# Node stage of a graph-network kernel in two parts: the 160 gathered columns of all node tiles first, then the 192 skip columns

**Profile.** The page is one execution under the profiler, slowest core; times in us unless marked ns, Lnnn a source line. Parts: engine busy times, 40 slices in busy tenths (PEclk is TensorE's granted clock), DMA queues, the critical chain, the costliest instruction groups (busy, mean ns, idle before and its releaser), DMA issues.

```text
span 1436.8 us, 21679 instructions
## 1 busy us (share of the span) xinstructions
PE 949.4 (66%) x5666; PEld 805.0 (56%) x5666; DVE 889.9 (62%) x3687; ACT 437.1 (30%) x843; POOL 1078.8 (75%) x842
## 2 busy tenths in 40 slices
PE   8323886867867768867685675775867778679200
PEld 5212775756756657656574564665756667568100
DVE  7502876766756667677676565675756657568106
ACT  5101433423323333233332322332423233235100
POOL 1574887878877788888877878778888788887880
PEclk9755987887877877778777687787876778789655
DMA  9521455544545454455454544545455455555557
GB/s 336 145 73 37 77 102 99 77 105 76 102 77 98 79 98 80 101 77 103 78 100 77 100 77 78 96 78 100 79 103 77 86 95 80 100 77 86 54 52 265
DMA packets 118149, 139.45 MB, mean 97 GB/s; under 512 B 29761, under 2 KB 93761, under 8 KB 118081
## 3 DMA queue, kind: packets, MB, share of 16 engines
q0 software_dynamic: 79872, 75.03, 36.4%
q1 hardware_dynamic: 38208, 63.80, 13.8%
HBM read 86.10 MB, written 52.66 MB: 97 GB/s over the span
## 4 chain that ended last, share of the span: by engine, by line
POOL 29%; DMA 27%; issue 15%; PE 15%; another core or an unknown queue 6%; DVE 5%; ACT 1%; POOLq 0%; DVEq 0%; SPq 0%; ACTq 0%
DMA sums<-spare,add_idx 13%; DMA sums<-to_add,add_idx 13%; POOL sums L334 11%; POOL turn_space L316 8%; POOL rows L316 5%; PE o_ps L437 5%; POOL spare L316 5%; PE d_ps L452 2%; PE t_ps L421 2%; PE w_ps L405 2%; DVE products_space L709 1%; DVE products_space L680 1%; DMA spare<-sums 1%; PE hid_ps L387 0%
## 5 line engine op out<-in xcount | busy, mean ns | idle before, releaser
L437 PE MATMUL o_ps<-w,pT 128*128 128x96 f32 (+1 forms) x2496 | 396.3, 315 | 70.9 <-issue 36.0
L437 PEld LDWEIGHTS o_ps<-w,pT 128*128 128x128 f32 (+1 forms) x2496 | 373.3, 228 | 114.6 <-issue 83.2
L334 POOL DMA_INDIRECT sums<-to_add,add_idx x208 | 329.8, 1585 | 85.7 <-issue 62.4
L334 POOL DMA_INDIRECT sums<-spare,add_idx x208 | 329.3, 1583 | 71.4 <-issue 47.4
L452 PE MATMUL d_ps<-msg,same 128*128 128x192 f32 x832 | 210.8, 385 | 119.7 <-ACT to_add L555 46.3
L543 ACT ACTIVATE msg<-o_ps 128x448 f32<-128x448 f32 x208 | 113.4, 545 | 569.3 <-remote 286.4
L421 PE MATMUL t_ps<-w,products_space 128*128 128x128 f32 (+1 forms) x1248 | 224.5, 309 | 79.3 <-issue 48.2
L452 PEld LDWEIGHTS d_ps<-msg,same 128*128 128x128 f32 x832 | 164.2, 229 | 158.7 <-issue 138.9
L722 DVE TENSOR_TENSOR radial<-msg,rhat 128x192 f32<-128x192 f32 x208 | 73.4, 353 | 275.7 <-ACT msg L543 169.7
L534 ACT ACTIVATE pT<-t_ps 128x512 f32<-128x512 f32 (+1 forms) x312 | 185.4, 595 | 180.3 <-remote 93.1
L316 POOL DMA_INDIRECT turn_space<-node_table,to_idx x192 | 190.2, 990 | 58.5 <-issue 53.9
(11 more groups left out here) (86 smaller groups left out, 841.8 us busy)
## 6 DMA issues: line engine op xcount, KB each, us to landing
from_row<-nodes_row SPq DMA_DIRECT2D x52, 512.0 KB
ef<-edge_t SPq DMA_DIRECT2D x52, 256.0 KB
spare<-sums SPq DMA_DIRECT2D x9, 480.0 KB, 8.0
sums<-zeros SPq DMA_DIRECT2D x6, 672.0 KB, 8.8
sums<-to_add,add_idx POOLq DMA_INDIRECT x208
sums<-spare,add_idx POOLq DMA_INDIRECT x208
turn_space<-node_table,to_idx POOLq DMA_INDIRECT x192
sums<-spare SPq DMA_DIRECT2D x10, 240.0 KB
```

Source lines behind the costliest of these rows:

```text
L334: pool.indirect_dma_start(sums[t], bass.IndirectOffsetOnAxis(ap=add_idx[:, 2 * v + h, j:j + 1], axis=0), to_add[2 * v + h][:, j, :], None, ...
L437: ins = nc.tensor.matmul(o_ps[m][:, base + oc:base + oc + n], pT[c][u % 2][:, cols], w[0:ROWS[c], wc:wc + n], start=(q == 0 and c == 0), s ...
```

**Timings so far.**

- time, median of 3 runs: 1429.97 us (1428.16 to 1433.38)
- profiled execution, own time: 1438.69 us
- its span: 1436.8 us
- mean granted TensorE clock: 0.757
- GpSimd busy: 1078.8 us (75%)
- TensorE busy (matmuls): 949.4 us (66%)
- VectorE busy: 889.9 us (62%)
- ScalarE busy: 437.1 us (30%)
- chain of waits: GpSimd, DMA, issue, TensorE: 29%, 27%, 15%, 15%

**Reference program.**

```python
h = jnp.maximum(_layernorm(x, axis=-1), 0.0)
s = h[:, :64]; v = h[:, 64:].reshape(N, 32, 3)
skip_s = s @ W_skip0                                # 64 -> 96
skip_v = jnp.einsum('nmi,mk->nki', v, W_skip1)      # 96 columns
s = s @ W_nl0                                       # 64 -> 64
v = jnp.einsum('nmi,mk->nki', v, W_nl1)             # 96 columns
rhat = edge_attr / jnp.linalg.norm(edge_attr, axis=-1, keepdims=True)
w = relu(edge_feature @ W_fc1) @ W_fc2              # 224 weights an edge
xs, xv = s[dst], v[dst]                             # the gather of 160 columns
tp = concatenate([...products of w, xs, xv, sqrt(3) * rhat...])
agg = segment_sum(tp, src, num_segments=N) / 32     # the scatter
out_s = agg_s @ W_out_s + skip_s
out_v = einsum(agg_v, W_out_v) + skip_v
return x + concatenate([silu(out_s[:, :64]), sigmoid(out_s[:, 64:96]) * out_v])
```

**Patch.** The node stage handles tiles in pairs. A first pass makes only the 160 gathered columns of each tile and stores them as before (`node_rows`). A second pass on TensorE and ScalarE makes the 192 skip columns from the same transposed rows, which are then stored to the first table of sums in one piece for each five tiles. The copy of the transposed rows out of PSUM takes two tiles at once. GpSimd squares the edge vectors only once all nodes are centred; ScalarE's root of them and VectorE's work on them come after the first pass, and VectorE scales the weights ahead of that. The first scatter, rather than a gather, waits for the stores of the skip columns. The warm-up matmuls on the weights stay.

```diff
--- before.py
+++ after.py
+PAIRS = -(-NT // 2)
@@ -122,8 +123,9 @@
         x_sb = sb("x_sb", [P, NT, F])
         turn_space = sb("turn_space", [P, NT * F + NT * 2 * P])
         h_sb = turn_space[:, 0:NT * F].rearrange("p (t f) -> p t f", t=NT)
-        spare = sb("spare", [P, max(NT * (S + M + 3 * V), UNROLL * J * (G_END + M))])
-        node_out = spare[:, 0:NT * (S + M + 3 * V)].rearrange("p (t f) -> p t f", t=NT)
+        spare = sb("spare", [P, UNROLL * J * G_END + NT * M])
+        node_rows = spare[:, 0:NT * F].rearrange("p (t f) -> p t f", t=NT)
+        skip = spare[:, UNROLL * J * G_END:].rearrange("p (t m) -> p t m", t=NT)
         bn = sb("bn", [P, NT, 6])
         mean_var = sb("mean_var", [P, NT, 2])
         node_std = sb("node_std", [P, 5, NT])
...
@@ -258,12 +261,15 @@
 
             for c in range(STEPS):
                 sp.wait_ge(rows_ready, (c + 1) * CH)
-                sp.dma_start(table_d[:, step_of(c), :], node_out[:, step_of(c), SO:SO + F]).then_inc(table_out, 16)
+                sp.dma_start(table_d[:, step_of(c), :], node_rows[:, step_of(c), :]).then_inc(table_out, 16)
                 clear(2, ZERO_RUNS[c:c + 1])
-                sp.dma_start(sums_d[0][:, step_of(c), 0:SO], node_out[:, step_of(c), 0:SO]).then_inc(skip_out, 16)
-                sp.dma_start(sums_d[0][:, step_of(c), SO:M], node_out[:, step_of(c), SO + F:]).then_inc(skip_out, 16)
+            load_from(1, 1)
+            for c in range(STEPS):
+                sp.wait_ge(skip_ready, (c + 1) * CH)
+                sp.dma_start(sums_d[0][:, step_of(c), :], skip[:, step_of(c), :]).then_inc(skip_out, 16)
             for b in range(LOOP):
-                load_from(b + 1, (b + 1) % 2)
+                if b > 0:
+                    load_from(b + 1, (b + 1) % 2)
                 load_features(b + 2, b % 2)
             with sp.Fori(1, BLOCKS // LOOP - 1) as i:
                 for v in range(LOOP):
@@ -295,6 +301,7 @@
             nc.gpsimd.memset(zeros[:], 0.0).then_inc(zero_set, 1)
 
             pool.wait_ge(vec_in, 16)
+            pool.wait_ge(centered, STEPS)
             for i in range(3):
                 ins = nc.gpsimd.tensor_tensor(vlen[:, 2 + i, :], vec[:, :, i], vec[:, :, i], ALU.mult)
             ins.then_inc(sq_ready, 1)
@@ -310,8 +317,8 @@
                         pool.wait_ge(prod_ready, 4 * (b - ROWS_LOOP) + 2 * h + 2)
                     elif b == 0 and h == 0:
                         pool.wait_ge(table_out, 16 * STEPS)
-                    elif b == UNROLL // 2 and h == 0:
-                        pool.wait_ge(skip_out, 16 * 2 * STEPS)
+                    elif b == UNROLL and h == 0:
+                        pool.wait_ge(skip_ready, NT)
                     for j in range(J):
                         pool.indirect_dma_start(
                             rows[2 * v + h][:, j, SC:CR], None, table,
@@ -327,6 +334,8 @@
                         t = table_of(b, p)
                         if j % 2 == 0:
                             pool.wait_ge(sums_ready, 4 * b + 2 * h + 1 + j // 2)
+                        if b == 0 and p == 0:
+                            pool.wait_ge(skip_out, 16 * STEPS)
                         if scattered(t, b, p) == 0:
                             pool.wait_ge(zeroed, 16 * (2 * len(ZERO_RUNS) + 1))
                         else:
@@ -353,29 +362,56 @@
                 nc.tensor.matmul(d_ps[:], ident, w[:, 0:GE], start=True, stop=True)
 
 
-            def turn_node(t):
-                if t % CH == 0:
-                    pe.wait_ge(centered, t // CH + 1)
-                if t >= 2:
-                    pe.wait_ge(turned_sb, t - 1)
-                nc.tensor.transpose(t_ps[t % 2][0:3 * V, 0:P], h_sb[:, t, 0:3 * V], ident)
-                nc.tensor.transpose(t_ps[t % 2][0:3 * V, P:2 * P], h_sb[:, t, S:F], ident).then_inc(turned, 1)
-
-            def project_node(t):
-                op = (o_ps + w_ps)[t % 4]
-                pe.wait_ge(turned_sb, t + 1)
-                if t >= 4:
-                    pe.wait_ge(rows_ready, t - 3)
-                nc.tensor.matmul(op[:, 0:SO + S], hT[0:S, t, 0, :], w[0:S, W_NS:W_NS + SO + S],
-                                 start=True, stop=False, skip_group_check=True)
-                nc.tensor.matmul(op[:, SO + S:SO + S + 6 * V], hT[0:3 * V, t, 1, :], w[0:3 * V, W_NV:W_NV + 6 * V],
-                                 start=False, stop=True, skip_group_check=True).then_inc(projected, 1)
-
-            turn_node(0)
-            for t in range(NT):
-                if t + 1 < NT:
-                    turn_node(t + 1)
-                project_node(t)
+            def tiles_of(k):
+                return range(2 * k, min(2 * k + 2, NT))
+
+            def turn_nodes(k):
+                pe.wait_ge(centered, tiles_of(k)[-1] // CH + 1)
+                if k >= 2:
+                    pe.wait_ge(turned_sb, k - 1)
+                for n, t in enumerate(tiles_of(k)):
+                    nc.tensor.transpose(t_ps[k % 2][0:3 * V, 2 * n * P:(2 * n + 1) * P], h_sb[:, t, 0:3 * V], ident)
+                    ins = nc.tensor.transpose(t_ps[k % 2][0:3 * V, (2 * n + 1) * P:(2 * n + 2) * P],
+                                              h_sb[:, t, S:F], ident)
+                ins.then_inc(turned, 1)
+
+            def project_nodes(k):
+                op = (o_ps + w_ps)[k % 4]
+                pe.wait_ge(turned_sb, k + 1)
+                if k >= 4:
+                    pe.wait_ge(rows_ready, 2 * (k - 3))
+                last = tiles_of(k)[-1]
+                for n, t in enumerate(tiles_of(k)):
+                    nc.tensor.matmul(op[:, n * F:n * F + S], hT[0:S, t, 0, :], w[0:S, W_NS + SO:W_NS + SO + S],
+                                     start=(n == 0), stop=False, skip_group_check=True)
+                    ins = nc.tensor.matmul(op[:, n * F + S:(n + 1) * F], hT[0:3 * V, t, 1, :],
+                                           w[0:3 * V, W_NV:W_NV + 3 * V],
+                                           start=False, stop=(t == last), skip_group_check=True)
+                ins.then_inc(projected, 1)
+
+            turn_nodes(0)
+            for k in range(PAIRS):
+                if k + 1 < PAIRS:
+                    turn_nodes(k + 1)
+                project_nodes(k)
+
+            def skip_nodes(k):
+                op = (o_ps + t_ps)[k % 4]
+                if k >= 4:
+                    pe.wait_ge(skip_ready, 2 * (k - 3))
+                elif k < 2:
+                    pe.wait_ge(rows_ready, NT)
+                last = tiles_of(k)[-1]
+                for n, t in enumerate(tiles_of(k)):
+                    nc.tensor.matmul(op[:, n * M:n * M + SO], hT[0:S, t, 0, :], w[0:S, W_NS:W_NS + SO],
+                                     start=(n == 0), stop=False, skip_group_check=True)
+                    ins = nc.tensor.matmul(op[:, n * M + SO:(n + 1) * M], hT[0:3 * V, t, 1, :],
+                                           w[0:3 * V, W_NV + 3 * V:W_NV + 6 * V],
+                                           start=False, stop=(t == last), skip_group_check=True)
+                ins.then_inc(skip_done, 1)
+
+            for k in range(PAIRS):
+                skip_nodes(k)
 
             def fc1(b, par, i):
 
@@ -416,6 +452,8 @@
                     pe.wait_ge(prod_ready, 2 * g + 2)
                 if valid(g - 1, GROUPS) or c == 2:
                     pe.wait_ge(pT_ready, 3 * g + c - 1)
+                else:
+                    pe.wait_ge(skip_ready, NT)
                 a, e = CHUNKS[c]
                 for j in range(J):
                     ins = nc.tensor.transpose(t_ps[(3 * u + c) % 2][0:ROWS[c], j * P:(j + 1) * P],
@@ -490,32 +528,39 @@
                 nc.scalar.activation(node_std[:, 0, tt], mean_var[:, tt, 1], ACT.Sqrt,
                                      bias=eps[:, 0:1]).then_inc(std_ready, 1)
 
-            def copy_node(t):
-                act.wait_ge(turned, t + 1)
-                nc.scalar.activation(hT[0:3 * V, t, :, :],
-                                     t_ps[t % 2][0:3 * V, 0:2 * P].rearrange("p (a b) -> p a b", a=2),
+            def copy_nodes(k):
+                act.wait_ge(turned, k + 1)
+                n = min(2, NT - 2 * k)
+                nc.scalar.activation(hT[0:3 * V, 2 * k:2 * k + n, :, :],
+                                     t_ps[k % 2][0:3 * V, 0:2 * n * P].rearrange("p (t a b) -> p t a b", a=2, b=P),
                                      ACT.Copy).then_inc(turned_sb, 1)
 
             def copy_products(t):
 
-                act.wait_ge(projected, t + 1)
-                nc.scalar.activation(node_out[:, t, :], (o_ps + w_ps)[t % 4][:, 0:SO + S + 6 * V], ACT.Copy,
-                                     scale=node_std[:, 1, t:t + 1]).then_inc(rows_ready, 1)
+                act.wait_ge(projected, t // 2 + 1)
+                nc.scalar.activation(node_rows[:, t, :], (o_ps + w_ps)[t // 2 % 4][:, t % 2 * F:(t % 2 + 1) * F],
+                                     ACT.Copy, scale=node_std[:, 1, t:t + 1]).then_inc(rows_ready, 1)
 
```

(58 more changed lines are left out.)

**Outcome.** New time over old: 1.0087, so slower.

The changed kernel is slower. Over 37 executions each, in turns, the kernel before took 1438.08 us and the changed one 1447.39 us in the median, 9.3 us more. Some executions of either kernel take over 1.5% more than its fastest; the ratio of the others is 1.0087, 95% interval 1.0065 to 1.0110, which is 12.5 us of 1438.08. The forecast was 8 us less.

The account below looks back on a forecast made before the run. The prediction took GpSimd to bound the kernel, its start waiting for the node table's last store, which TensorE's node stage sets. Gathers about 8 us earlier and an unchanged wait gave 1430 - 8 = 1422 us, range 1411 to 1433 us.

Parts of the forecast that it names:

- 8 us earlier: Start of GpSimd's gathers: table lands sooner, last rows at about 32.5 us instead of 40.7, gathers about 8 us earlier.
- The step that failed: First pass on TensorE: pairs scaled by columns to 0.19 and 0.26 us, 0.54 us a tile less, 13.5 us in all.
- The skip pass: Second pass, some 14 us on TensorE: falls while first gathers are issued, over about when the first rows are there.
- the wait of GpSimd ahead of its first scatter: GpSimd behind the 56 gathers issued ahead: its 15.15 us wait for the first sums keeps its length.
- The extra stall of up to 16.91 us: TensorE and ScalarE: one more stall ahead of the first scatter, giving about 1439 us; slower by over 0.5% had 0.16.
- the end moves one for one with the start of the gathers: GpSimd, whole kernel: it issues gathers and scatters almost without pause, so gathers 8 us earlier end the kernel 8 us earlier.

**Why the prediction was wrong.**

**The main cause.** The change took 192 of 352 columns a tile out of the first pass, and with them TensorE lost its full clock: the granted clock went from 1.00 to 0.50 (2.4 to 1.2 GHz) at about 14 us in one execution and between 21 and 25 us in another, and stayed low to the end of the node work. The first pass ended at 49.8 us instead of 40.2 us, and the gathers, for which GpSimd waits and behind which all its later work lines up, started 9.0 us later (53.41 instead of 44.43 us) instead of 8 us earlier. The changed kernel took 1.0087 of the time before (1.0065 to 1.0110). With the removed columns computed again in the first pass, and thrown away, the clock stayed at 1.00, the gathers started at 43.95 us instead of 53.41, and the ratio to the kernel before went from 1.0087 to 1.0030, 8 of the 12.5 us. Without the skip pass in both, the same edit took it from 1.0073 to 1.0014. The edit adds work to the engine that is waited for, so what it won is that engine's rate. It also gave each tile its own bank and hand-over to ScalarE; a kernel with those, one tile at a time, but with the narrow matmuls of 160 columns lost its clock all the same, so it was not they that kept it. The time of that kernel is the one that fits badly: its gathers started at 50.86 us, yet its ratio was 1.0034 (0.9996 to 1.0073). That the lost clock made the gathers late is in the traces; that the late gathers cost these 8 us rests on the two comparisons with and without the wide first pass.

**The step that failed.** The forecast scaled the two matmul pairs of a tile (one matmul of the program is two records in the trace, a pair) by their columns, from 0.47 and 0.52 us to 0.19 and 0.26, and took the full clock as given. Both halves were wrong. At full clock, in the first microseconds of the changed kernel, the pairs took 0.36 and 0.39 us, so a tile saved 0.24 us and not 0.54: 0.97 us instead of 1.21, with pairs of tiles and with single ones alike. At that pace 25 tiles are 24 us and the gathers could have started near 37 us, an estimate from these rows, so this error alone would not have turned the start of the gathers to later; no run had that start, and what the kernel would have taken with it is open. After the fall the pairs took 0.62 and 0.67 us, a tile 1.71 us (3.43 for two), 41% more than the 1.21 us before the change. That is the term that turned the sign.

**Why the columns did not scale.** At full clock the pair with 64 rows fell only from 0.47 to 0.36 us when its columns went from 160 to 64, so most of its time does not go with its columns. Each matmul record comes with a weight load of 128 columns, whatever it multiplies: at the low clock two loads took 0.50 us, for pairs of 64 and of 96 columns alike, which took 0.62 and 0.67 us. The loads are thus a likely part of the time that stays; no run changed them. The width alone does not set the spacing either. With its matmuls cut in two along the columns, the kernel before took 1.42 us a tile for the same 352 columns instead of 1.21, and its pairs of 64 and 96 columns took 0.30 us each in the mean, where two in a row multiplied the same transposed rows. The Trainium skill, "TensorE: Matmul & The Clock Gate", section "LDWEIGHTS (loading the stationary operand)", has the load time go by the columns of the stationary operand and not by its rows; the trace agrees (two 64x128 and two 96x128 loads both 0.50 us at 1.2 GHz).

**What let the clock fall, and what stays open.** Neither narrow matmuls nor pairs of tiles did it alone. Narrow matmuls that still made all 352 columns kept 1.00; pairs with wide matmuls kept 1.00; narrow matmuls on 160 columns fell with pairs and without them, with a skip pass behind them and without. What the three kernels whose clock fell have in common is the removed columns, beside the same transposes. Why that let the clock fall is not shown. TensorE's busy time gave no sign: 4.00 of 4.00 us in the stretch in which it fell. The same page, section "Part 1: The HAM clock gate", says that throttled is the default and activity releases it. The kernel before agrees, with 0.50 from 49 to 57 us, where TensorE was busy 0.00 of 8.00 us; in the first execution of the changed kernel the clock fell under a busy record without a gap, so the profile's busy time is no measure of that activity here.

**The skip pass.** The forecast let it run for free behind the first gathers. It did not: at the low clock it lasted from 50 to 83 us on TensorE and to 100 us on ScalarE, and held a gather for 5.32 us. Yet taking it out gave only 0.14% with the narrow first pass and 0.16% with the wide one, both within the intervals; GpSimd then stood about 20.8 us ahead of its first scatter instead of 15.0 to 16.8, which takes back most of the gain.

**What held, and how far.** The forecast had the wait of GpSimd ahead of its first scatter keep its length. It came near: 15.15 us before, 16.83 after, but 20.8 us in the kernels without a skip pass. In the kernel before, ScalarE copied messages once amid the 56 early gathers, at 104.91 us, and next at 134.33 us, behind the last of them; in all the other kernels the first copy came only behind the last (145.55 us in the changed one). So the wait moved with the stream of gathers. The extra stall of up to 16.91 us that the forecast named as its way to a slower time did not come: the kernel was slower for another reason. That the end moves one for one with the start of the gathers, as the forecast had it, is neither shown nor ruled out: with the matmuls of the kernel before cut in two, the gathers started 5.3 us later, 0.37% of the time, and the ratio was 1.0020 (0.9985 to 1.0054).

**The size of the rest.** The first scatter moved by 16 us, the time by 12.5 us (a ratio of 1.0087; the medians moved by 9.3 us). Of the 16 us, 9.0 are the late start of the gathers, 5.3 the wait for the skip columns and 1.7 the longer wait ahead of the scatter. Even with the wide first pass, where the gathers started 0.5 us earlier than before, the first scatter came 5.6 us later; the ratio of 1.0030 (0.9999 to 1.0060) that is left there is not clear of noise. The stretch from the first scatter to the end varied between 1283 and 1300 us over the profiled executions of all these kernels, as much as the largest of these shifts. That it makes up for part of a late start was not tested.

**What to carry to other kernels.**

Do not scale a short matmul by its columns: read the start-to-start spacing at the new width and in the new order (here 0.36 us for a pair of 64 columns against 0.47 for 160, and 0.30 where two pairs in a row shared their transposed rows). And when a change takes work from a TensorE that runs in step with another engine, ask whether it will keep its clock, and look at the granted clock by stage before anything else: 45% of the columns, at the low clock, cost more time here than all of them at the full one. Busy time hides it, since a slower matmul counts as longer busy.

**What the runs showed of the hardware.**

- The granted clock fell from 1.00 to 0.50 in stretches in which TensorE was recorded busy 4.00 of 4.00 us, and it did not come back in the 33 us of unbroken matmuls of 96 columns that followed in the skip pass.
- The moment of the fall changed between two executions of the same kernel, about 14 us and 21 to 25 us, and moved the start of the gathers from 53.4 to 50.1 us.
- Removing a wait of 5 to 6 us from GpSimd's queue ahead of its first scatter lengthened its next wait from 15.0 and 16.8 us to 20.8 us.
